# Cross-attention, self-attention and MLP on eight cores: fp32 scores on row tiles in place of bf16 parts

## What was changed

Queries and keys stay fp32. The q and k weights are laid out with 32 output rows per head (row 0 zero, 16 rows of the head, the rest zero), so that a projection of 128 outputs gives four heads, each in its own strip of 32 partitions, and it is copied straight into `keys` and `queries`. Row 0 of each key strip is one, row 0 of each query strip takes the negated maximum. A score or maximum product reads 17 rows of a strip and runs on that row tile; four heads stand on the four row tiles. The parts, their DRAM tensors and their loads are gone. The projections have four output groups of 128 where there were two. Score banks are taken in pairs, so that Exp reads 1,024 columns at once, and the last score bank of the mask is an fp32 product with the identity.

```diff
-K_PARTS = [0, 0, 0, 1, 1, 2]
-Q_PARTS = [0, 1, 2, 0, 1, 0]
-Q_ORDER = sorted(range(len(Q_PARTS)), key=lambda i: Q_PARTS[i])
-NPART = 3
-PR = DH * len(K_PARTS)
...
+N4 = H // PH
+RW = P // PH
+KR = 1 + DH
...
+    key0 = gap(Job("key", L0, g4=0, cs=pairs[0]))
...
+    rest = [Job("key", L0, g4=g, cs=cs) for g in range(1, N4) for cs in pairs]
+    soon = [gap(one) for one in (values[0], rest[0], values[1], rest[1], values[2], values[3], *rest[2:])]
+    soon[0].set_ones = True
+    maxima(PASSES[0], [(turn2, 1), (turn3, 1), (key1, 1)] + [(x, 3) for x in soon])
...
-    for i, (o, chunk) in enumerate((o, chunk) for o in range(DC) for chunk in CROSS.chunks):
-        near(3, 5 + i).fills.append(Job("key", CROSS, o=o, chunk=chunk))
...
+    ahead = [Job("key", CROSS, g4=g, cs=cs) for g in range(N4) for cs in pairs] + [Job("value", CROSS, ts=ts) for ts in T_GROUPS]
+    for i, one in enumerate(ahead):
+        near(1, 2 + i).fills.append(one)
+    near(2, 1).loads.append("masks")
...
-        k_dram = [dram(f"k_parts_{s.name}", (NPART, D, s.keys)) for s in STAGES]
-        q_dram = [[dram(f"q_parts_{s.name}_{h}", (P, NPART, NG, HQ)) for h in range(NHALF)] for s in STAGES]
...
+        keys_l0 = sb("keys_l0", [P, N4, KV])
+        keys_cross = sb("keys_cross", [P, N4, KV])
+        keys_self = sb("keys_self", [P, N4, S])
+        queries = sb("queries", [P, NSET, N4, HQ])
...
-                def load_keys(st, g, piece, some=range(len(K_PARTS))):
-                    k0, k1 = key_pieces[st, g][piece]
...
-                        src = k_dram[st.index][part, g * GW:(g + 1) * GW, k0:k1].rearrange("(h d) t -> d h t", d=DH)
-                        sp.dma_start(keys(st)[i * DH:(i + 1) * DH, g * GH:(g + 1) * GH, k0:k1], src).then_inc(key_at[st, g, k0][0], 16)
...
-                def load_max_rows(job):
-                    unit, part = job.of.unit, job.of.part
-                    sp.wait_ge(*job.use.read)
-
-                    d = queries[PR:PR + NPART, unit.slot, part * PH:(part + 1) * PH, :]
-                    dst = bass.AP(tensor=d.tensor, offset=d.offset, ap=[list(d.ap[0]), [P, MAX_ROWS], [1, P]])
-                    sp.dma_start(dst, max_rows[0:NPART * MAX_ROWS, :]).then_inc(job.loaded_at[0], 16)
-
...
-                def second_part(job):
-                    cw = job.width
-                    f, p = job.proj[:, 0:cw], job.parts[:, :, 0:cw]
-                    dve.wait_ge(*job.use.read)
-                    nc.vector.tensor_tensor(f, f, p[:, 0, :], ALU.subtract).then_inc(rest_step.sem, 1)
-                    dve.wait_ge(*job.rest_at)
-                    nc.vector.tensor_copy(p[:, 1, :], f).then_inc(rest_made.sem, 1)
-                    if job.third_on_dve:
-                        dve.wait_ge(*job.second_at)
-                        nc.vector.tensor_tensor(p[:, 2, :], f, p[:, 1, :], ALU.subtract).then_inc(parts_made_dve.sem, 1)
...
-                def split_maxima(one, step):
-
...
+                def negate_maxima(one):
+
+                    for use in {item.use.bank: item.use for item in one.maxima}.values():
+                        dve.wait_ge(*use.read)
+                    if one.n:
+
+                        dve.wait_ge(*max_at[one.n - 1].use.read)
+                    n = HT * PH
+                    dst = neg_max[:, :, :].rearrange("p t (j r) -> p t j r", r=RW)[:, :, :, 0]
+                    src = part_max[:, one.n % 2, 0:n * one.st.NCH].rearrange("p (t j c) -> p t j c", t=HT, j=PH)
+                    nc.vector.tensor_reduce(dst, src, AX.X, ALU.max, negate=True).then_inc(max_ready.sem, 1)
...
                     if job.kind == "max":
-                        if job.of.n:
-
-                            dve.wait_ge(*max_at[job.of.n - 1].loaded_at)
-                        nc.vector.tensor_copy(max_rows[:, :], b[0:NPART * MAX_ROWS, 0:P]).then_inc(use.read[0], 1)
+                        q = queries[:, job.of.unit.qset, job.of.g4, :]
+                        nc.vector.tensor_tensor(q, b[:, 0:HQ], q, ALU.add).then_inc(use.read[0], 1)
...
+                def pad_first(n, scale):
+                    if n == HEAD_W[0]:
+                        act.wait_ge(first_zero, 1)
+                    act.wait_ge(first_loaded["w", n], 16)
+                    for c in range(DC):
+                        last = nc.scalar.activation(padded(n)[:, c], dense[n][:, c].rearrange("p (h d) -> p h d", d=DH), ACT.Copy, scale=scale)
+                    last.then_inc(first_padded, 1)
...
+                    def exp(c, how=ACT.Exp):
+                        r, e, b = weights_of(slot, c)
+                        act.wait_ge(*slot.uses[c].full)
+                        nc.scalar.activation(e, b, how).then_inc(slot.uses[c].read[0], 1)
+
+                    if slot.copied:
+                        exp(0, ACT.Copy)
+                        exp(1)
                         for job in slot.mids:
                             work(job)
...
+                    if job.kind == "key":
+                        if job is jobs["key", L0, None][0]:
+                            act.wait_ge(mean_set, 4 + PH)
+                        for k, c in enumerate(job.cs):
+                            c0, cw = job.st.chunks[c]
+                            last = nc.scalar.activation(keys[job.st][:, job.g4, c0:c0 + cw], banks(use)[:, k, 0:cw], ACT.Identity, bias=one_row[:, 0:1])
+                        last.then_inc(use.read[0], 1)
+                    if job.kind == "k":
+                        dst = keys_self[:, :, job.half * HQ:(job.half + 1) * HQ]
+                        nc.scalar.activation(dst, flat(use).rearrange("p (g t) -> p g t", g=N4), ACT.Identity,
+                                             bias=one_row[:, 0:1]).then_inc(use.read[0], 1)
...
-                def scores(slot, c):
+                pe.wait_ge(ident_made, 2)
+                pe.wait_ge(mean_set, 3)
+
+                def scores(slot, c, some):
+
                     one, i = slot.step
-                    unit, st, use, t = one.unit, one.st, slot.uses[c], one.tiles(i)[c // TB]
-                    r = st.rows[t]
+                    st, use, tiles = one.st, slot.uses[c], one.tiles(i)
                     if i == 0 and c == 0:
-                        pe.wait_ge(*max_at[one.n].loaded_at)
+                        pe.wait_ge(*max_at[one.n].use.read)
                     if use.before:
                         pe.wait_ge(*use.before)
-                    with_mask = st.masked and c not in DVE_MASKED + POOL_MASKED
-                    for k in range(HB):
-                        j = one.head(c % TB * HB + k)
-
-                        mm = nc.tensor.matmul(bank(use)[0:r, k * HQ:(k + 1) * HQ], keys(st)[0:PR + NPART, unit.g * GH + j, t * P:t * P + r],
-                                              queries[0:PR + NPART, unit.slot, j, :], start=k == 0, stop=k == HB - 1 and not with_mask,
-                                              skip_group_check=True)
+                    with_mask = st.masked and c not in COPIED
+                    for k, t in enumerate(tiles):
+                        r = st.rows[t]
+                        for e in range(2):
+                            j = 2 * c + e
+                            mm = nc.tensor.matmul(banks(use)[0:r, e, k * HQ:(k + 1) * HQ], keys[st][j * RW:j * RW + KR, one.g4, t * P:t * P + r],
+                                                  queries[j * RW:j * RW + KR, one.unit.qset, one.g4, :], start=k == 0,
+                                                  stop=k == len(tiles) - 1 and not with_mask, tile_position=(j * RW, 0), skip_group_check=True)
+                        if k == 0 and not with_mask and len(tiles) > 1:
+                            make_maxima(some)
                     if with_mask:
-                        for k in range(NPART):
-                            m = mask_parts[:, k, t, unit.half * HQ:(unit.half + 1) * HQ]
-                            mm = nc.tensor.matmul(bank(use).rearrange("p (j q) -> p j q", j=HB), ident_b[:, :],
-                                                  m.unsqueeze(1).broadcast_to([P, HB, HQ]), start=False, stop=k == NPART - 1, skip_group_check=True)
+                        m = mask_k[:, tiles[0]:tiles[-1] + 1, one.half * HQ:(one.half + 1) * HQ]
+                        if one is first_self and i == 0:
+                            pe.wait_ge(mask_clamped, 1)
+                        for e in range(2):
+                            mm = nc.tensor.matmul(banks(use)[:, e].rearrange("p (t q) -> p t q", t=ST), ident[:, :], m,
+                                                  start=False, stop=True, skip_group_check=True)
                     mm.then_inc(use.full[0], 1)
+                    if with_mask or len(tiles) == 1:
+                        make_maxima(some)
 
                 def make_maxima(some):
                     for item in some:
-                        unit, st = item.of.unit, item.of.st
...
```

(206 more changed lines are left out.)

619 lines of the change are left out of this document (219 added, 400 removed).

## What the kernel has to compute

```python
def xattn(x, kv, ...):                       # x (8,512,256), kv = context (8,1601,256), 16 heads of 16
    xn, kvn = rmsnorm(x, gq), rmsnorm(kv, gkv)
    q, k, v = heads(xn @ wq.T), heads(kvn @ wk.T), heads(kvn @ wv.T)
    attn = softmax(einsum('bshd,bkhd->bhsk', q, k) * 16 ** -0.5)
    return xn + einsum('bhsk,bkhd->bshd', attn, v) @ wo.T + bo
def block(x, xa, mask, ...):
    h = layernorm(x); x = x + mha(h, h, ..., mask=mask)      # self, 512 keys
    h = layernorm(x); x = x + mha(h, xa, ..., mask=None)     # cross, 1601 raw context tokens
    h = layernorm(x); return x + gelu(h @ fc1.T + b1) @ fc2.T + b2
out = block(xattn(x, ctx), ctx, mask)
```

## Where the time went without the edit

| stretch, us | what runs | TensorE busy | VectorE busy |
|---|---|---|---|
| 0 to 110 | norms, projections, parts, first maxima | 49.1 | 49.4 |
| 110 to 300 | L0 steps (eight passes of seven steps) | 180.3 | 139.2 |
| 300 to 340 | between L0 and self | 26.9 | 22.2 |
| 340 to 440 | self steps (eight passes of two steps), first cross maxima | 83.4 | 85.1 |
| 440 to 580 | cross steps (eight passes of seven steps) | 134.9 | 118.5 |
| 580 to 637 | last passes and MLP | 52.0 | 9.2 |

### Profiler output for the unedited kernel

The page is one execution under the profiler, slowest core; times in us unless marked ns, Lnnn a source line. Parts: engine busy times, 40 slices in busy tenths (PEclk is TensorE's granted clock), DMA queues, the critical chain, the costliest instruction groups (busy, mean ns, idle before and its releaser), DMA issues. The chain is left out here.

```text
span 637.2 us, 11023 instructions; the slowest of 8 cores (627.7 to 637.2 us)
## 1 busy us (share of the span) xinstructions
PE 526.6 (83%) x4082; PEld 284.7 (45%) x4082; DVE 423.6 (66%) x1004; ACT 332.2 (52%) x652; POOL 125.0 (20%) x108
## 2 busy tenths in 40 slices
PE   3644451999699999897767897779899999998988
PEld 2422231555245555444533453324455555554377
DVE  3644370788978987333269997589878888883040
ACT  2330011667467676684307775614476766765822
POOL 1334500003800000123415554400100000001010
PEclk9996695999799999999889998776999999998999
DMA  6968997024000002143431684624020000000000
GB/s 150 251 122 103 116 112 78 1 63 147 0 2 2 1 1 104 46 116 99 77 73 31 101 104 60 116 34 132 1 76 2 2 1 2 3 1 1 1 10 25
DMA packets 38470, 37.74 MB, mean 59 GB/s; under 512 B 5195, under 2 KB 34316, under 8 KB 38412
## 3 DMA queue, kind: packets, MB, share of 16 engines
q1 hardware_dynamic: 38418, 37.04, 31.2%
HBM read 28.20 MB, written 8.59 MB: 58 GB/s over the span
## 5 line engine op out<-in xcount | busy, mean ns | idle before, releaser
L937 DVE TENSOR_REDUCE part_max<-psum 128x1 f32<-128x401 f32 (+1 forms) x512 | 263.6, 566 | 74.3 <-PE psum L1275 73.9
L1102 ACT ACTIVATE probs<-psum 128x512 f32<-128x512 f32 (+1 forms) x448 | 237.5, 604 | 134.9 <-PE psum L1249 130.3
L1275 PE MATMUL psum<-keys_ctx,queries 96*128 96x401 bf16 (+1 forms) x512 | 165.8, 356 | 37.8 <-DMA keys_ctx<-k_parts_L 23.9
L1249 PE MATMUL psum<-queries,keys_ctx 99*128 99x256 bf16 (+1 forms) x832 | 144.9, 279 | 18.7 <-issue 16.6
L1301 PE MATMUL psum<-probs,values_ctx 128*17 128x256 f32 (+1 forms) x1664 | 116.4, 387 | 0.2
L1249 PEld LDWEIGHTS psum<-queries,keys_ctx 99*128 99x128 bf16 (+1 forms) x832 | 75.5, 101 | 71.7 <-issue 23.5
L1275 PEld LDWEIGHTS psum<-keys_ctx,queries 96*128 96x128 bf16 x512 | 50.2, 99 | 112.3 <-issue 55.9
L1301 PEld LDWEIGHTS psum<-probs,values_ctx 128*17 128x17 f32 (+1 forms) x1664 | 36.0, 97 | 46.8 <-issue 23.1
L844 POOL TENSOR_TENSOR t_rstd<-t_spread,neg_half 128x2 f32<-128x2 f32 x6 | 4.3, 710 | 265.9 <-DVE t_spread L1008 265.9
L935 DVE CUSTOM_DVE_ANT_0 junk<-psum,masks 128x512 bf16<-128x512 f32 x64 | 41.6, 681 | 10.2 <-PE psum L1275 10.1
L822 POOL TENSOR_TENSOR probs<-probs,masks 128x512 f32<-128x512 f32 x32 | 40.7, 1273 | 36.0 <-ACT probs L1107 36.0
(11 more groups left out here) (107 smaller groups left out, 531.8 us busy)
## 6 DMA issues: line engine op xcount, KB each, us to landing
keys_ctx<-k_parts_cross SPq DMA_DIRECT2D x12, 400.2 KB, 7.5
keys_ctx<-k_parts_L SPq DMA_DIRECT2D x6, 400.2 KB, 14.3
masks<-in_L_xattn_fc_w SPq DMA_DIRECT2D x2, 1024.0 KB, 8.1
k_parts_cross<-keys_self SPq DMA_DIRECT2D x6, 300.8 KB, 4.3
keys_ctx<-in_ctx_T SPq DMA_DIRECT2D x2, 800.5 KB, 5.2
probs<-in_ctx SPq DMA_DIRECT2D x3, 512.0 KB, 10.2
queries<-q_parts_L SPq DMA_DIRECT2D x24, 64.0 KB, 2.7
queries<-q_parts_self SPq DMA_DIRECT2D x24, 64.0 KB, 2.5
```

The lines of the kernel that those rows point to most:

```text
L937: op = nc.vector.tensor_reduce(dst, bank(use)[:, 0:cw], AX.X, ALU.max)
L1102: nc.scalar.activation(weights_of(c), bank(use)[0:rows_of(c)], ACT.Exp).then_inc(use.read[0], 1)
L1249: mm = nc.tensor.matmul(bank(use)[0:r, k * HQ:(k + 1) * HQ], keys(st)[0:PR + NPART, unit.g * GH + j, t * P:t * P + r], queries[0:PR + NPAR ...
L1275: nc.tensor.matmul(bank(use)[:, 0:cw], queries[0:PR, unit.slot, j, qt * P:(qt + 1) * P], keys(st)[0:PR, unit.g * GH + j, c0:c0 + cw], star ...
```

## Timing with the edit

Run time went up by 83.4%.

The kernel takes 1173.81 us (median of four runs, 1165.72 to 1196.07) against 637.68 us before (four runs too). The ratio, taken over the runs in which no die ran at a lower clock than the other, is 1.834, 95% interval 1.820 to 1.849. The kernel is 536 us slower. The mean granted clock of TensorE, 0.92 on both dies before, is 0.65 on both.

What follows compares the result with a forecast made beforehand. Bounds: waits on DRAM trips at stage heads, GpSimd's mask split, and TensorE and almost VectorE in the steps. Savings of 35 (start), 8 (mask), 20 (L0 to self), 20 (self, first cross maxima) and 7 (steps) sum to 90: 548 us, 522 to 590.

Steps and rivals of the forecast that it cites:

- In the steps, TensorE is busy throughout: Steps before the change: TensorE busy throughout and VectorE almost, with eight scores at 0.11 us and sixteen weighted sums in 0.99 us.
- no more than before: Steps: if row tiles overlap like column tiles, scores cost 0.06 us and maxima 0.09 us, not above the old cost.
- VectorE becomes the bound: Steps: VectorE's reductions stay and limit the step; only five small operations splitting the maxima go, saving 7 us over the steps.
- An fp32 product of 256 columns takes 0.216 us alone: Steps: the time of one fp32 product by itself, from which the score and maximum costs on four tiles were taken.
- Row tiles overlap as column tiles do: Steps: assumed that four products on row tiles run together, as four on column tiles do, sixteen in 0.99 us.
- The doubled projections fit into TensorE's slack: Projections: their doubling, about 18 us of TensorE, was to fit into the slack.
- 35 us at the start: Head of L0: without the DRAM trip, its steps start near 75 us instead of 110, saving 35 us.
- 20 between L0 and self: Transition from L0 to self: removing the trip through DRAM gives back 20 us.
- The 8 us of the mask split: At 170 us, where GpSimd splits the mask and TensorE issues half its usual work: removing the split gives back 8 us.
- Self steps and first cross maxima save 20 us: Self steps and first cross maxima: 20 us saved, since the loads and the PSUM mask additions go.
- The strongest way to slower, row tiles that don't overlap, 715 us: Steps: without overlap, 112 steps add 165 us to 548, about 715 us; chance of slower 0.09.
- the sum's 4.3 us a step: Steps without overlap: eight scores at 0.216 us and 4.6 maxima at 0.34 us make 4.3 us instead of 2.8.

## Review

### Why the prediction was wrong

The prediction was 548 us, and 536 us were added instead of 90 saved. The main cause is the clock of TensorE. The change replaced bf16 products of 96 and 99 rows by fp32 products of 17 rows, and in the steps the granted clock went from 1.0 to 0.5 (of the two levels, 2.4 to 1.2 GHz), while the profile shows TensorE busy for 20.00 of 20 us in both kernels. Two runs show it from both ends. With nothing else changed in the new kernel than 32 rows read per product, 15 of them zeros, the clock rose from 0.65 to 0.91 and the time fell from 1173.81 to 886.59 us: 287 of the 536 us. With nothing else changed in the products of the old kernel than 17 rows read in place of 99 and 96 (the other rows' share of the sums and the maximum left out, and Exp scaled by 1/16), the clock fell from 0.92 to 0.60 and the time rose from 643.78, a run of the old kernel beside these, to 891.49 us. At the full clock a step of the new kernel takes 4.37 us with 17 rows or with 32, so it is the clock that the rows change, and not the work.

The fp32 columns come second: with the score and maximum products on the upper bf16 halves, one pass over the columns in place of four (0.11 us in place of 0.432 for 256 columns at the full clock), and 32 rows, the kernel took 731.57 us, another 155 less. The 88 us that are left against 643.78 were not taken apart; in that kernel's trace the L0 steps take 254.4 us against 176.7 before and the cross steps, at clock 0.5 once more, 219.6 against 163.0, while the start is 41 us shorter.

Point by point:

- *"In the steps, TensorE is busy throughout"; on four row tiles scores and maxima cost "no more than before", and "VectorE becomes the bound".* This is the step that failed. The sum took every duration at the clock of the kernel before; a loss of clock was put at nothing, without a reason. Of the loss, 287 us came back with the clock, and VectorE, in place of becoming the bound, was busy for 3.8 to 4.5 of 10 us in the cross steps. The Trainium skill, "TensorE: Matmul & The Clock Gate", section "What's actually happening", says that the gate follows how busy TensorE has recently been. The traces agree that a sparse TensorE stands at the lower clock: six products from 100 to 110 us of the kernel before, at 0.50. They also show one at 0.5 that is busy by the profile for 20.00 of 20 us, when its products read 17 rows; as that busy share can hold waiting inside the pipeline, this is not shown to contradict the page.
- *"An fp32 product of 256 columns takes 0.216 us alone", so scores at 0.06 and maxima at 0.09 us on four tiles.* A misreading of the trace: fp32 products leave two records each (832 records for the 416 score products of the cross stage, 416 with the bf16 halves), so the product takes 0.432 us. Four-fold overlap of it gives 0.108 us, just the 0.11 us of the bf16 product that it replaces; on these products there was nothing to win, even at the full clock.
- *Row tiles overlap as column tiles do.* Right in part. The timeline of the new kernel shows eight score products, sixteen records, in 1.16 us at clock 1.0; alone they would take 8 x 0.432 = 3.46 us:

```profile
1120.96 1.16 PE L1043 MATMUL psum<-queries,keys_cross 17*128 17x256 f32 x16
```

  That is 3.0 times. The Trainium skill, "TensorEngine Tiling (Array Packing)", section "Theoretical Speedup", gives up to 4 times for 32 rows or fewer; the trace is below it. With the maxima between them it is worse. At clock 1.0, with 32 rows, steps without maxima take 2.31 and 2.97 us by turns and one with five takes 4.37 us, so a maximum adds 0.35 us, about half of the 0.68 us (401/256 x 0.432) that we estimate for it alone: two tiles' worth. No run put the products in another order. A cross pass at clock 1.0 takes 28.8 us against 19.6 before.
- *The doubled projections fit into TensorE's slack.* They don't. With 32 rows, L0 steps that carry a cross projection take 9 to 14 us. The timeline of such a step (TensorE and ScalarE):

```profile
224.13 5.31 PE L1138 MATMUL psum<-masks,late_w 128*128 128x401 f32 x8
...
231.29 1.02 ACT L908 ACTIVATE probs<-psum 128x1024 f32<-128x1024 f32 x1 [9.49 <-PE psum L1043]
232.21 1.08 ACT L964 ACTIVATE keys_cross<-psum,one_row 128x401 f32<-128x401 f32 x2
233.33 0.70 PE L1043 MATMUL psum<-queries,keys_l 32*128 32x256 f32 x4 [2.05 <-ACT keys_cross L964]
```

  The projection takes 5.31 us of TensorE, mostly at clock 0.5 (2.96 us where another one meets clock 1.0), and one of the two pairs of score banks; the next scores wait until ScalarE has done an Exp and emptied it. L0's steps then take 328.4 us, the same number of cross steps 235.3; before, the two were 176.7 and 163.0. No run took the projections out, so their share of the difference is read from the trace and not shown.
- *The removed trips through DRAM give back 35 us at the start and 20 between L0 and self.* The first came to 27 us (first weighted sums at 88.2 in place of 115.4 us). With one pass over the columns it is 74.7 us, and the forecast was 75: the fp32 columns of the first scores and maxima account for most of the miss. The second turned into a loss: 64.3 us in place of 49.8, 59.7 with 32 rows. With one pass over the columns it is 47.0, though the projections stay fp32 and twice as wide, so the loss lies in the clock and in the fp32 columns of the first self scores and maxima. The 8 us of the mask split can't be told apart in L0 steps that grew by 255 us.
- *Self steps and first cross maxima save 20 us.* They went from 99.6 to 182.7 us, 141.9 with 32 rows and 100.3 with one pass over the columns: 41 us of it the rows and their clock, 42 the fp32 columns.
- *The strongest way to slower, row tiles that don't overlap, 715 us.* The right side for the wrong reason: they do overlap, and the time came out far above. That the sum's 4.3 us a step is close to the 3.50 to 4.37 us of most steps with 32 rows at clock 1.0 is luck: there, products of twice the length overlap about by half.

### What to carry to other kernels

Before making products narrower, ask what the rows of the array that they read will do to the granted clock: a profile with TensorE busy throughout doesn't say that its clock will stay. Look at the clock beside the busy share in a window of the steps, and where strips are padded, try reading the padding: here it costs nothing per product and gave back 287 us, though the 886.59 us that were left are still far above the 643.78 of the kernel before. Count products, not records, when a duration of fp32 is taken from a trace.

### What the runs showed that was not expected

Reading zeros changes the clock: 17 rows per tile gave 0.50 in the cross steps, 32 rows gave 1.00, with the same instructions. Rows alone don't decide it, though: with 32 rows and one pass over the columns TensorE was busy for 18.84 of 20 us and stood at 0.50. Nor do 96 and 99 rows hold it by themselves: in the kernel before, while VectorE reduces the first cross maxima for 9.35 of 10 us, TensorE has 30 products, stands at 0.50, and still counts as busy throughout (TensorE, weight loads, VectorE, ScalarE, GpSimd; clock; DMA):

```profile
430.00:440.00 10.00, 10.00 (x30) 3.81 (x31) 9.35 (x20) 2.77 (x5) 0.00 (x0) 0.50 0.71 210
```

The clock can stay at either level under the same work. In the kernel after, the first step of a self pass takes 14.05 us (611.85 to 625.90) at clock 0.5, and the same step of the next pass 7.71 us (639.68 to 647.39) at 1.0. A window that starts with the second:

```profile
640.00:660.00 20.00, 19.28 (x132) 9.45 (x125) 8.98 (x28) 7.48 (x8) 6.58 (x6) 0.98 0.00 1
```

Six dense products put into every L0 and cross step of the kernel after, to hold the clock, raised its mean from 0.64 to 0.78 on the slowest core and still made the kernel slower: 1271.01 us against 1173.81.
